# Quantised layer of a four-layer gated transformer: the pieces of its second quantisation follow one another on VectorE, with no maxima of the attention between

## The chip, the cores and the metric

The kernel runs on one core of a Trainium2 chip. The engines are TensorE (PE in the profile, with PEld for its weight loads), VectorE (DVE), ScalarE (ACT), GpSimd (POOL) and SyncE (SP, here only a DMA queue). The metric is the device time of one launch in microseconds, the median of several runs. Every time below is in microseconds unless it says ns.

## The reference, cut to what matters

Four layers, each an attention block over a context followed by a feed-forward block, both added to `x` through `tanh` gates. Only the pieces around the change are shown: the feed-forward of layer 1 (the quantised, "bit" layer), and the form of the attention of layers 1 and 2, which run beside it.

```python
def act_quant(x):
    scale = 127.0 / jnp.clip(jnp.max(jnp.abs(x), axis=-1, keepdims=True), 1e-05)
    q = jnp.clip(jnp.round(x * scale), -128.0, 127.0) / scale
    return x + jax.lax.stop_gradient(q - x)

def bitlinear(x, w, b):
    xq = act_quant(rmsnorm(x))          # first quantisation 128 wide, second 512 wide
    wq = weight_quant(w)
    return jnp.einsum('bsd,fd->bsf', xq, wq) + b

h = bitlinear(x, w1, b1)                # (rows, 512)
h = jax.nn.gelu(h, approximate=False)
return bitlinear(h, w2, b2)             # (rows, 128)

# attention, 16 heads of width 8, 256 queries and keys
scores = jnp.einsum('bhqd,bhkd->bhqk', Q, K) / sqrt(8)   # + adj and a mask (layer 1), mask (layer 2)
weights = jax.nn.softmax(scores, axis=-1)
out = jnp.einsum('bhqk,bhkd->bqhd', weights, V)

x = x + jnp.tanh(g_xattn[1]) * _L1_xattn_ref(_layernorm(x), ctx, ctx, ...)
x = x + jnp.tanh(g_ffn[1]) * _L1_ffn_ref(_layernorm(x), ...)
```

The batch is 8 sequences of 256 rows of 128.

## The kernel before, in words

The batch is cut into four turns of two sequences (512 rows, four tiles of 128 rows). Turns go in pairs, and the two turns of a pair are half a layer apart, so that an attention of one turn runs beside the feed-forward of the other. The quantised layer of the first turn of a pair runs beside the attention of layer 1 of the second turn, and that of the second turn beside the attention of layer 2 of the first. So there are four **stages** that hold a quantised layer: in order of time they are called A (beside attention 1), B (beside attention 2), C (beside attention 1) and D (beside attention 2).

Each engine's program is written as generators that yield due times, and `play` always takes the next piece of the generator whose due time is smaller, so that the numbers behind the `yield`s are what fixes the order of the instructions on an engine. They delay nothing on the chip: an engine issues its instructions in that fixed order and stops where a semaphore isn't there yet.

The attention is a row of **slots**, each with one half of four PSUM banks (two banks, used in turn). A slot of kind max on PE computes the scores of two heads (in attention 1 four matmuls L589 that add the bias and four L594; in attention 2 two L589 and four L594), and VectorE takes their row maxima (`maxima`, L1313, one TENSOR_REDUCE). PE may start a slot only when the slot two before has been read. There are sixteen maxima in a stage, numbered 0 to 15, eight for each sequence. After maximum 7 VectorE splits the eight values into two bf16 parts (L1319, L1320), PE transposes them (L604), ScalarE copies them out and SP puts them as extra rows under the queries (the shift), which the scores for the exponentials (L621) need.

The quantised layer's second quantisation takes the GELU's output `hh` (tile `rl`) on VectorE: the row maximum (L1547), the mean square (L1458), which POOL turns into a reciprocal root (`root`, L359), then `quantise`:

```python
yield at + gap
root(i)                       # waits for POOL, then L1462 to L1466: five steps on 128x4
...
yield at + 2 * gap            # L1470: four tiles of 128x512 times their factor
...
yield at + 3 * gap            # L1474: clip and round, 128x2048
...
yield at + 4 * gap            # L1476: back to integers in bf16, 128x2048, then "f1_qh"
```

PE transposes the result at due time 34 (L840, tile `ex`), ScalarE copies it out (L1134), PE multiplies by the second weights (L846), and VectorE adds it up at due time 47 (L1552). The slots of the attention are due every 1.3 from 18.0 on, those on VectorE 0.6 later. POOL computes the root at due time 22.0, and behind it the three parts of the next keys (L393 to L396).

Of the kernel before, what the change touches and what calls it, by code (L numbers as in the profile page):

```python
# [26 lines left out]
E0, F0 = 8, 512  # L27
# [103 lines left out]
def flamingo(nc, A, out, turns=TURNS):  # L131
# [4 lines left out]
    with ctx:  # L136
# [84 lines left out]
        hh = rl  # L221
        qf_ahead = ex[:, 0, :]
        kb = ex[:].rearrange("p j k -> p (j k)").bitcast(bf16)
        qh = kb[:, 0:NT * F0].rearrange("p (t f) -> p t f", t=NT)
# [33 lines left out]
        def bank(n, width=512):  # L258
            return ps[:, n, 0:width]
# [3 lines left out]
        def sem(name):  # L263
            if name not in sems:
                sems[name] = ctx.enter_context(nc.semaphore(name))
            return sems[name]

        def place(i, a):

            return 6 * (i // 2) + 2 * a + i % 2  # L270
# [5 lines left out]
        def of(name, i, per, n):  # L276

            return sem(f"{name}_{i % 2}"), per * (i // 2) + n
# [909 lines left out]
        def _(dve):  # L1188
# [42 lines left out]
            def root(i):  # L1231

                s = i % 2
                roots[s] += 1
                dve.wait_ge(sem(f"rstd_ready_{s}"), roots[s])
# [21 lines left out]
            def add_to_x(i, n, src, gate):  # L1257

                s = i % 2
                dve.scalar_tensor_tensor(x[s][:], src, gate, x[s][:], ALU.mult, ALU.add)\  # L1260
                   .then_inc(sem(f"x_done_{s}"), 1)
                dve.wait_ge(*of("x_done", i, 8, n))
# [8 lines left out]
            def query_parts(m, src, rest):  # L1271

                dve.wait_ge(*upto("qf", m, 1))
                if m:
                    dve.wait_ge(sem("q_stack"), 16 * HP * NSEG * m)
                step(dve.tensor_copy(qp[:, 0, :], src))
                step(dve.tensor_tensor(rest, src, qp[:, 0, :], ALU.subtract))
                step(dve.tensor_copy(qp[:, 1, :], rest))
                dve.tensor_tensor(qp[:, 2, :], rest, qp[:, 1, :], ALU.subtract).then_inc(sem("qp"), 1)
# [175 lines left out]
            def quantise(i, src, dst, F, n, at, gap, done):  # L1455

                s = i % 2
                dve.tensor_scalar(vare[s][:], cols[:, 0, :], 1.0 / F, EPS, ALU.mult, ALU.add)\  # L1458
                   .then_inc(sem(f"var_ready_{s}"), 1)
                yield at + gap  # L1460
                root(i)
                step(dve.tensor_tensor(cols[:, 2, :], cols[:, 1, :], rstd[s][:], ALU.mult))  # L1462
                step(dve.tensor_scalar(cols[:, 3, :], cols[:, 2, :], 1e-5, None, ALU.max))
                step(dve.reciprocal(cols[:, 4, :], cols[:, 3, :]))
                step(dve.scalar_tensor_tensor(cols[:, 5, :], cols[:, 4, :], 127.0, rstd[s][:], ALU.mult, ALU.mult))
                step(dve.tensor_scalar(cols[:, 6, :], cols[:, 3, :], wmean[:, n:n + 1], 1.0 / 127.0,  # L1466
                                       ALU.mult, ALU.mult))
                yield at + 2 * gap
                for t in range(NT):
                    ins = dve.tensor_scalar(src[:, t, :], src[:, t, :], cols[:, 5, t:t + 1], -128.0,  # L1470
                                            ALU.mult, ALU.max)
                step(ins)
                yield at + 3 * gap
                step(dve.tensor_scalar(src, src, 127.0, MAGIC, ALU.min, ALU.add))  # L1474
                yield at + 4 * gap
                dve.tensor_scalar(dst, src, -MAGIC, None, ALU.add).then_inc(sem(done), 1)  # L1476

            def next_norm(i, n):

                statistics(i, x[i % 2])  # L1480
                yield OVER[n] + 2.0
                normal(i, x[i % 2])
# [47 lines left out]
            def bit_layer(i):  # L1530

                s = i % 2
                yield 0.0
                dve.wait_ge(*of("xn_ready", i, 8, 4))
                step(dve.tensor_tensor(y[:], xn[s][:], xn[s][:], ALU.mult))
                dve.tensor_reduce(cols[:, 1, :], xn[s][:], AX.X, ALU.max, apply_absolute_value=True)
                step(dve.tensor_reduce(cols[:, 0, :], y[:], AX.X, ALU.add))
                yield from quantise(i, xn[s][:], qx, D, 0, 6.0, 0.0, "f1_qx")
                for t in range(NT):
                    yield 13.1 + t  # L1540
                    dve.wait_ge(sem("f1_h_ps"), NT * i + t + 1)
                    dve.scalar_tensor_tensor(hT[:, 0, t, :], bank(5 + t % 2), cols[:, 6, t:t + 1], W["l1_b1"][:],
                                             ALU.mult, ALU.add).then_inc(sem("f1_y"), 1)
                yield 20.0
                dve.wait_ge(sem("f1_gelu"), NT * (i + 1))
                dve.wait_ge(sem("f1_sq"), NT * (i + 1))
                step(dve.tensor_reduce(cols[:, 1, :], hh[:], AX.X, ALU.max, apply_absolute_value=True))  # L1547
                yield from quantise(i, hh[:], qh, F0, 1, 20.0, 2.6, "f1_qh")
                yield OVER[1]
                dve.wait_ge(sem("f1_o_ps"), i + 1)  # L1550
                for t in range(NT):
                    ins = dve.scalar_tensor_tensor(y[:, t, :], bank(7)[:, t * P:(t + 1) * P], cols[:, 6, t:t + 1],  # L1552
                                                   W["l1_b2"][:], ALU.mult, ALU.add)
                step(ins)
                add_to_x(i, 4, y[:], tg[:, 5:6])
                yield from next_norm(i, 1)
                yield OVER[1] + 7.0
                query_parts(place(i, 2), qf_ahead, ex[:, 1, :])
# [45 lines left out]
            def head_experts(i):  # L1604
# [56 lines left out]
                add_projected(i, 8, bank(5), W["l3_fbo"], 7, lg)  # L1661

            layers = (selu_experts, bit_layer, silu_experts, head_experts)
            for at, ff in order:
                play((attention(*at) if at[1] < 3 else class_attention(at[0])) if at else None,
# [223 lines left out]
```

## Time and profile before

| | |
|---|---|
| median of 3 runs | 1873.44 (1872.65 to 1873.51) |
| the profiled execution's own time | 1866.83 |
| its span, first to last instruction | 1864.8 |
| PE busy | 72% |
| VectorE busy | 53% |
| ScalarE busy | 41% |
| POOL busy | 21% |
| mean granted TensorE clock | 0.838 of 2.4 GHz |

The shares are means over stages with different limits. What a moved instruction is worth is read from the stage it stands in: which engine the others wait for there, and whether the chain that ended last runs through it. All times in rows are counted from the span's start.

### The profile page before, as it was taken

How to read it: one execution, taken by the hardware profiler on the slowest of the kernel's cores; microseconds unless marked ns; L12 is line 12 of the kernel's file. 1: busy time of each engine (PE TensorE's matmuls, PEld its weight loads, DVE VectorE, ACT ScalarE, POOL GpSimd, SP SyncE). 2: the span in 40 equal slices, each digit the busy share in tenths (PEclk: the TensorE clock that was granted, in tenths of full speed). 3: DMA queues.
4: the chain of work that ended last, by engine and by line, in shares of the span. 5: the costliest groups of instructions: out<-in, count | busy, mean ns of one | idle time of the engine just before them, and what ended most of it. 6: DMA issues, size and time to landing. Idle time of an engine off the chain costs nothing.

```text
span 1864.8 us, 21130 instructions
## 1 busy us (share of the span) xinstructions
PE 1351.1 (72%) x7792; PEld 666.1 (36%) x7836; DVE 992.7 (53%) x2268; ACT 757.2 (41%) x1106; POOL 397.4 (21%) x462
## 2 busy tenths in 40 slices
PE   3558979765758897857576797976575789786756
PEld 2324545441223444521212455544122344452111
DVE  2447547656764534452652763765676453445342
ACT  0035644521424162245367563443141416224635
POOL 4415021112021000024324502211202100001424
PEclk9869989877659898968679998998765989796959
DMA  8203122121021100012422312210102110002221
GB/s 255 71 18 67 42 68 53 40 51 17 2 34 18 18 1 1 1 38 83 67 63 52 68 47 62 52 46 18 17 4 32 22 15 2 1 1 45 69 67 58
DMA packets 49221, 78.57 MB, mean 42 GB/s; under 512 B 15056, under 2 KB 34272, under 8 KB 48496
## 3 DMA queue, kind: packets, MB, share of 16 engines
q0 software_dynamic: 18752, 34.69, 8.2%
q1 hardware_dynamic: 25616, 25.25, 7.0%
q10 hardware_dynamic: 4752, 17.30, 3.1%
q8 instruction: 62, 1.02, 0.2%
q14 instruction: 39, 0.32, 0.1%
HBM read 52.63 MB, written 2.10 MB: 29 GB/s over the span
## 4 chain that ended last, share of the span: by engine, by line
PE 50%; DVE 23%; issue 9%; ACT 8%; DMA 5%; POOL 4%; SPq 1%; another core or an unknown queue 0%; ACTq 0%; POOLq 0%; DVEq 0%
PE ps L775 6%; DVE nm L1313 6%; PE ps L791 4%; PE ps L640 4%; PE ps L589 4%; PE ps L886 3%; PE ps L942 3%; PE ps L876 3%; PE ps L931 3%; PE ps L888 3%; PE ps L594 2%; ACT hT L1176 2%; DVE pT L1332 2%; DVE acc L1451 2%; PE ps L621 2%
## 5 line engine op out<-in xcount | busy, mean ns | idle before, releaser
L1313 DVE TENSOR_REDUCE nm<-ps 128x4 f32<-128x1024 f32 x192 | 231.0, 1222 | 101.0 <-PE ps L594 99.9
L1176 ACT ACTIVATE hT<-ps,w_l_b 128x512 f32<-128x512 f32 x256 | 158.8, 684 | 105.2 <-PE ps L931 103.0
L359 POOL TENSOR_TENSOR rstd<-vare,mhalf 128x4 f32<-128x4 f32 x40 | 40.7, 1019 | 690.4 <-DVE vare L1246 606.3
L775 PEld LDWEIGHTS ps<-l_ring,hT 128*128 128x128 f32 x1152 | 154.3, 206 | 91.9 <-issue 91.2
L775 PE MATMUL ps<-l_ring,hT 128*128 128x128 f32 x1152 | 159.6, 291 | 36.3 <-DVE acc L1451 33.5
L1521 DVE SCALAR_TENSOR_TENSOR hT<-ex,rl 128x512 f32<-128x512 f32 x144 | 110.2, 776 | 128.9 <-ACT rl L1106 113.5
L791 PE MATMUL ps<-xT,l_ring 128*128 128x512 f32 x288 | 164.0, 660 | 17.4 <-DMA l_ring<-in_l_wio 9.3
L931 PE MATMUL ps<-ex,w1s 96*128 96x512 bf16 x256 | 104.9, 452 | 65.4 <-ACT hT L1176 45.4
L406 POOL DMA_DIRECT2D kS<-kp x144 | 80.9, 569 | 333.1 <-PE ps L621 332.8
L1054 ACT ACTIVATE pT<-ps 128x1024 f32<-128x1024 f32 x128 | 128.4, 1027 | 48.8 <-PE ps L621 47.6
L640 PE MATMUL ps<-pT,vA 128*32 128x256 f32 x1536 | 120.2, 440 | 37.1 <-ACT oT L1032 29.7
L1105 ACT ACTIVATE ex<-ps,l_exp_bias 128x512 f32<-128x512 f32 x144 | 98.8, 686 | 117.1 <-PE ps L791 116.4
L1656 DVE SCALAR_TENSOR_TENSOR rl<-ps,w_l_b,gate 128x512 f32<-128x512 f32 x64 | 48.0, 750 | 171.4 <-PE ps L942 148.9
L1054 ACT ACTIVATE pT<-pT 128x1024 f32<-128x1024 f32 x64 | 67.6, 1057 | 104.5 <-DVE pT L1332 104.2
L1153 ACT ACTIVATE ex<-ps,w_l_bias 128x512 f32<-128x512 f32 x64 | 44.0, 687 | 158.5 <-PE ps L886 158.1
L594 PE MATMUL ps<-kS,qS 48*128 48x256 bf16 x768 | 85.7, 309 | 30.1 <-issue 17.7
L1106 ACT ACTIVATE rl<-ps,w_l_bi 128x512 f32<-128x512 f32 x144 | 98.5, 684 | 0.0
L942 PE MATMUL ps<-hT,w_l_w 128*32 128x512 f32 x512 | 81.8, 715 | 15.6 <-DVE rl L1656 13.0
L589 PE MATMUL ps<-b1q,ident_b 128*128 128x512 bf16 x240 | 71.0, 421 | 29.7 <-DVE nm L1313 16.5
L1586 DVE SCALAR_TENSOR_TENSOR hT<-ps,w_l_bias,ex 128x512 f32<-128x512 f32 x64 | 47.9, 749 | 82.5 <-PE ps L888 72.9
L621 PE MATMUL ps<-qS,kS 50*128 50x256 bf16 x768 | 80.3, 295 | 16.0 <-ACT pT L1054 10.9
L538 PE MATMUL ps<-w_ident,xn 128*128 128x128 f32 x112 | 27.6, 393 | 88.5 <-DVE xn L1253 88.5
(266 smaller groups left out, 2154.4 us busy)
## 6 DMA issues: line engine op xcount, KB each, us to landing
l_ring<-in_l_wio ACTq DMA_DIRECT2D x33, 512.0 KB, 3.7
gate<-f_gate_rows POOLq DMA_DIRECT2D x64, 256.0 KB, 3.7
kS<-kp POOLq DMA_DIRECT2D x144, 64.0 KB, 4.2
qS<-qp SPq DMA_DIRECT2D x144, 64.0 KB
w_l_w<-in_l_w SPq DMA_DIRECT2D x3, 1024.0 KB
ex<-gate POOLq DMA_DIRECT2D x24, 128.0 KB, 4.9
pT<-in_l_wo SPq DMA_DIRECT2D x1, 2048.0 KB
m<-in_mask_q POOLq DMA_DIRECT2D x4, 512.0 KB, 4.3
```

Source lines behind the costliest of these rows:

```text
L589: pe.matmul(bank(sl + g), ident_b[:], part.rearrange("p t k -> p (t k)"), start=k == 0, stop=False, skip_group_check=True)
L594: last = pe.matmul(bank(sl + g)[:, qt * S:(qt + 1) * S], qS[row:row + KS, j, at:at + P], kS[row:row + KS, j, b * S:(b + 1) * S], start=not ...
L621: last = pe.matmul(bank(sl + g)[:, kt * S:(kt + 1) * S], kS[row:row + KX, j, at:at + P], qS[row:row + KX, j, b * S:(b + 1) * S], start=not ...
L640: last = pe.matmul(ps[32 * g:32 * g + VW, 4, w % 2 * S:(w % 2 + 1) * S], vA[:, 2 * b + kt, 2 * HP * jj + g, :], pT[:, (2 * w + g // HP) % ...
L775: last = pe.matmul(bank(7)[:, t * P:(t + 1) * P], hT[:, e % 2, fc, t * P:(t + 1) * P], wo[:, fc * P:(fc + 1) * P], start=fc == 0, stop=fc ...
L791: pe.matmul(bank(5 + n % 2), ring[:, k % RING, 0, fc * P:(fc + 1) * P], xT[s][:], start=True, stop=True).then_inc(sem("f0_in"), 1)
L931: pe.matmul(bank(5 + n % 2), w1s[:, ep * P:(ep + 1) * P], st3[0:KS3, 4 * a + h, :], start=True, stop=True).then_inc(sem("f3_in"), 1)
L942: last = pe.matmul(ps[32 * h:32 * h + 32, 7, :], W["l3_w2"][:, k % NEP, :], hid3[:, (4 * k + h) % 8, :], start=True, stop=True)
L1054: act.activation(pT[:, v % NPB, :], scores, ACT.Exp).then_inc(sem("p_ready"), 1)
L1176: act.activation(hid3[:, n % 8, :], bank(5 + n % 2), ACT.Gelu, bias=W["l3_b1"][:, ep:ep + 1])\
L1313: dve.tensor_reduce(nm[:, 2 * b:2 * b + 2, :, j].rearrange("p t g -> p g t"), ps[:, sl:sl + 2, :].rearrange("p g (t k) -> p g t k", t=2), ...
L1521: dve.scalar_tensor_tensor(hT[:, e % 2, fc, :], ex[:, n % 4, :], ALPHA, rl[:, n % 4, :], ALU.min, ALU.add).then_inc(sem("f0_h"), 1)
```

## The change

One number changes, the distance between the due times of the five pieces of the second quantisation: 2.6 becomes 0.0, so all five are due at 20.0. The first quantisation had 0.0 already.

```diff
@@ DVE, bit_layer @@
                 yield 20.0
                 dve.wait_ge(sem("f1_gelu"), NT * (i + 1))
                 dve.wait_ge(sem("f1_sq"), NT * (i + 1))
                 step(dve.tensor_reduce(cols[:, 1, :], hh[:], AX.X, ALU.max, apply_absolute_value=True))
-                yield from quantise(i, hh[:], qh, F0, 1, 20.0, 2.6, "f1_qh")
+                yield from quantise(i, hh[:], qh, F0, 1, 20.0, 0.0, "f1_qh")
                 yield OVER[1]
```

The order of PE, ScalarE, POOL and SP stays as it was. On VectorE the order changes in the four stages. This is VectorE in stage A before, from the mean square of the second quantisation on (`nm` takes the maxima of the attention, `cols`, `rl` and `ex` are the quantisation's):

```order
L1458 TENSOR_SCALAR vare<-cols 128x4
L1313 TENSOR_REDUCE nm<-ps 128x2x2 x2
L1462 TENSOR_TENSOR cols<-cols,rstd 128x4
L1463 TENSOR_SCALAR cols<-cols 128x4
L1464 RECIPROCAL cols<-cols 128x4
L1465 SCALAR_TENSOR_TENSOR cols<-cols,rstd 128x4
L1466 TENSOR_SCALAR cols<-cols,wmean 128x4
L1313 TENSOR_REDUCE nm<-ps 128x2x2 x2
L1470 TENSOR_SCALAR rl<-rl,cols 128x512 x4
```

The same place on VectorE with the change:

```order
L1458 TENSOR_SCALAR vare<-cols 128x4
L1462 TENSOR_TENSOR cols<-cols,rstd 128x4
L1463 TENSOR_SCALAR cols<-cols 128x4
L1464 RECIPROCAL cols<-cols 128x4
L1465 SCALAR_TENSOR_TENSOR cols<-cols,rstd 128x4
L1466 TENSOR_SCALAR cols<-cols,wmean 128x4
L1470 TENSOR_SCALAR rl<-rl,cols 128x512 x4
L1474 TENSOR_SCALAR rl<-rl 128x2048
L1476 TENSOR_SCALAR ex<-rl 128x2048
L1313 TENSOR_REDUCE nm<-ps 128x2x2 x6
```

The two maxima (numbers 2 and 3) that stood between the mean square and the wait for POOL's root are gone from there, and so are the two (4 and 5) behind the five small steps.

The end of the quantisation on VectorE in stage B, as a difference (lines with - are before, with + the change):

```order
 L1470 TENSOR_SCALAR rl<-rl,cols 128x512 x4
-L1313 TENSOR_REDUCE nm<-ps 128x2x2 x2
-L1319 TENSOR_SCALAR nmp<-nm 128x4x8
-L1320 SCALAR_TENSOR_TENSOR nmp<-nm,nmp 128x4x8
 L1474 TENSOR_SCALAR rl<-rl 128x2048
-L1313 TENSOR_REDUCE nm<-ps 128x2x2 x2
 L1476 TENSOR_SCALAR ex<-rl 128x2048
 L1313 TENSOR_REDUCE nm<-ps 128x2x2 x6
+L1319 TENSOR_SCALAR nmp<-nm 128x4x8
+L1320 SCALAR_TENSOR_TENSOR nmp<-nm,nmp 128x4x8
+L1313 TENSOR_REDUCE nm<-ps 128x2x2 x8
```

Eight maxima, numbers 2 to 9, and the two steps that split the first eight have moved behind L1476. In stages A and C it is the same eight.

## Rows read from the trace of the kernel before

**Rows 1.** Chain that ended last, stage A: start, duration, engine, tile and line.

```profile
447.80 2.29 DVE cols L1547
450.27 2.26 DVE nm L1313 x2
...
453.94 1.22 DVE cols L1466
...
463.12 2.37 DVE nm L1313 x2
465.54 1.89 PE ps L589 x4
```

**Rows 2.** The same chain, first and last piece in B and C.

```profile
547.64 2.26 DVE nm L1313 x2
...
562.92 1.04 PE ps L589 x2
...
1335.66 2.26 DVE nm L1313 x2
...
1351.36 1.04 PE ps L589 x4
```

**Rows 3.** Timeline, stage B: shift, last quantisation piece, transposes, first exponential's scores.

```profile
562.22 0.37 ACT L1042 ACTIVATE nmT<-ps 32x256 bf16<-32x256 bf16 x1 [17.18 <-PE ps L604]
...
562.78 1.22 DVE L1476 TENSOR_SCALAR ex<-rl 128x2048 bf16<-128x2048 f32 x1
...
565.94 0.60 PE L840 MATMUL ps<-ident_b,ex 128*128 128x128 bf16 x4
...
568.14 0.59 PE L616 MATMUL ps<-l_bias_k,ident_b 128*128 128x512 bf16 x2
```

**Rows 4.** Timeline: root and L1470 in stage A; first quantisation in stage D.

```profile
450.35 1.04 POOL L359 TENSOR_TENSOR rstd<-vare,mhalf 128x4 f32<-128x4 f32 x1 [21.35 <-DVE vare L1458]
...
457.45 1.67 DVE L1470 TENSOR_SCALAR rl<-rl,cols 128x512 f32<-128x512 f32 x4
...
1418.62 0.16 DVE L1462 TENSOR_TENSOR cols<-cols,rstd 128x4 f32<-128x4 f32 x1 [0.53 <-POOL rstd L359]
...
1419.43 0.23 DVE L1466 TENSOR_SCALAR cols<-cols,wmean 128x4 f32<-128x4 f32 x1
```

**Rows 5.** Timeline of PE: first matmuls of slots in stages A and B.

```profile
441.84 1.87 PE L589 MATMUL ps<-b1q,ident_b 128*128 128x512 bf16 x4 [6.04 <-DMA qS<-qp]
444.19 1.89 PE L589 MATMUL ps<-b1q,ident_b 128*128 128x512 bf16 x4
...
448.52 1.04 PE L589 MATMUL ps<-b1q,ident_b 128*128 128x512 bf16 x4
...
451.46 1.04 PE L589 MATMUL ps<-b1q,ident_b 128*128 128x512 bf16 x4 [1.58 <-DVE nm L1313]
...
452.75 1.04 PE L589 MATMUL ps<-b1q,ident_b 128*128 128x512 bf16 x4
...
543.84 0.60 PE L589 MATMUL ps<-l_bias_q,ident_b 128*128 128x512 bf16 x2
...
553.85 1.03 PE L589 MATMUL ps<-l_bias_q,ident_b 128*128 128x512 bf16 x2 [2.68 <-DVE nm L1313]
...
555.36 1.03 PE L589 MATMUL ps<-l_bias_q,ident_b 128*128 128x512 bf16 x2
```

**Rows 6.** Stretches: length, busy of each engine (instructions), granted clock, DMA.

```profile
466.00:471.00 5.00, 4.86 (x20) 1.49 (x20) 2.47 (x3) 0.10 (x1) 0.00 (x0) 0.50 0.01 3
...
563.00:567.00 4.00, 4.00 (x18) 1.00 (x18) 3.18 (x3) 0.42 (x1) 0.00 (x0) 0.50 0.02 4
...
1351.30:1356.00 4.70, 4.44 (x21) 1.61 (x23) 3.14 (x3) 0.24 (x1) 0.00 (x0) 0.64 0.01 3
```

**Rows 7.** The same view, stage A after the quantised layer, and stage B there.

```profile
492.00:531.00 39.00, 27.46 (x168) 13.73 (x168) 19.68 (x35) 12.33 (x16) 7.80 (x13) 0.54 0.34 39
588.00:600.00 12.00, 10.68 (x121) 4.53 (x124) 3.57 (x7) 7.44 (x8) 1.72 (x3) 1.00 0.04 10
```

## What the change does to the time, predicted

> **What bounds the kernel now.** PE is busy for 72% and VectorE for 53% of the span; that says nothing about the place of the change, so I went to the chain that ended last and followed it through stage A. From the row maximum of the quantisation (L1547, 447.80) it stays on VectorE without a break: maxima, small steps, maxima, and so on, until maximum 9 ends and PE starts the next slot at 465.54 [rows 1]. The reader is to see that this stretch of the chain has one colour: PE, which is waiting for a free half of PSUM, is not on it. I call **block** the time from the moment at which the mean square is out (the first maxima behind it start) to PE's start behind maximum 9. It is 465.54 - 450.27 = 15.27 in A [rows 1], and 562.92 - 547.64 = 15.28 in B, 1351.36 - 1335.66 = 15.70 in C [rows 2]; D reads like B, with 15.28. All four lie on the chain, so whatever lengthens a block should lengthen the kernel. Behind the block the chain is PE's, then it changes hands among PE, VectorE and ScalarE; I found no transfer on it until the next attention's queries, and these are themselves started by the work before, so nothing downstream stands ready to soak up a delay.
>
> **What the change might give: nothing that the chain sees.** It has the integers ready earlier. The one who takes them is PE (L840). In B, the tightest, L1476 ends at 562.78 + 1.22 = 564.00 and PE comes to L840 at 565.94, with no idle time noted in its row [rows 3]: PE got there late for its own reasons, 1.9 after the data was there. PE's order isn't changed, so data that is there still earlier buys nothing. I cost this side at zero.
>
> **What it costs, step by step.** The work on VectorE is the same; only idle time can be added.
>
> 1. *The wait for POOL's root.* Before, two maxima (2.26) covered it. POOL's root took 1.04, starting 0.08 after 450.27 [rows 1, 4]; with some 0.03 for the signal VectorE now stands still for 0.08 + 1.04 + 0.03 = 1.15. That this wait is real is seen in the first quantisation, where a shorter cover left 0.53 of it open [rows 4]. Cost 1.15 a stage, and I see no way for it to be less than 1.0.
>
> 2. *L1476 ahead of maximum 9.* Before, its 1.22 stood behind maximum 9, beside PE's next slot, where it cost nothing. Now it stands ahead. Its cover is gone: 1.22 a stage.
>
> 3. *PE's pace.* When VectorE turns back to the maxima, two halves of PSUM are full. The remaining six maxima must be made slot by slot, while before a piece of the quantisation gave PE time. VectorE needs 2.37 / 2 = 1.18 for one [rows 1]. In attention 1 PE needs 1.29 a slot at 2.4 GHz (451.46 to 452.75) and 2.35 at 1.2 GHz (441.84 to 444.19); in attention 2 1.51 at 1.2 GHz (553.85 to 555.36) and, from 0.60 for the two bias matmuls in place of 1.03, an estimate of 0.95 at 2.4 GHz [rows 5]. I played it: the third maximum starts 0.1 after the first one's end plus one slot, the others at the slower of the two. At 2.4 GHz this leaves VectorE idle for 0.35 and then about 0.15 to 0.2 a maximum in attention 1, together 1.3; in attention 2 some 0.5. At 1.2 GHz the six slots cost 1.06 more each in attention 1 (6.4 on top), and 1.6 on top altogether in attention 2.
>
> 4. *Which clock.* PE has filled both halves at about 450 in A and then waits for VectorE: root wait 1.15, five small steps 2.7 as before (453.94 + 1.22 less 450.27 + 2.26, the end of the first two maxima), L1470 1.7 [rows 1, 3, 4], L1476 and the equally large L1474 2.4, one maximum 1.2; so it stands still for some 9.5, to about 459.6. Before, its longest wait inside a block was 2.7. After an idle stretch of 6.04 PE ran at 1.2 GHz (L589 in 1.87 for four) and was back at 2.4 GHz (1.04) 6.7 later; even behind 2.68 it was slow [rows 5]. So I expect PE to come back slow in all four stages, and to speed up within two or three slots. I take two slow slots of six in attention 1: 2 x 1.06 = 2.1. In attention 2, whose slots are shorter, more of them fall into the slow spell: 1.1 of the 1.6. Without the slow spells the sum would be 2 x 2.1 + 2 x 1.1 = 6.4 smaller. The Trainium skill's page "TensorE: Matmul & The Clock Gate", Part 1, has the same direction: the slow clock is the default, activity lifts it, an idle stretch brings it back. By that rule, which speaks against this change, the 6.4 stands; the row of 441.84 agrees.
>
> 5. *What comes back.* Before, PE was slow just behind the block, on the chain: granted 0.50 from 466 to 471, 0.50 from 563 to 567, 0.64 from 1351.3 to 1356 [rows 6]. With the change PE comes to this stretch out of a dense run of slots and should be fast. Of 5.0 slow in A 1 - 1.29/2.35 = 45% return: 2.3. In C the slow part is (1 - 0.64) / 0.5 of 4.7 = 3.4, of which 1.5 return. In B and D, 4.0 x (1 - 0.95/1.51) = 1.5.
>
> 6. *POOL beside VectorE.* L1466 took 1.22 in the block and 0.23 in the first quantisation [rows 1, 4], because POOL was at the next keys' parts. With the change the small steps slide 1 earlier against POOL's, and L1470 comes beside POOL too. I leave the stalls as they were; the bounds are none (0.9 to 1.6 less a stage) and one more of a POOL step's length (about 1.1 more). The Trainium skill's page "SBUF — State Buffer", section "SBUF: two separate sides", says that VectorE (in a mode with two ports, or with two SBUF inputs) and GpSimd lock one pair of ports for a whole instruction. By it L1470, which had no POOL work beside it before, could be held once: 4 x 1.1 = 4.4 more in the sum.
>
> **The sum.** A: 1.15 + 1.22 + 1.3 + 2.1 - 2.3 = 3.5. C: the same costs, less the 0.43 by which its block was longer already, less 1.5: 3.8. B and D: 1.15 + 1.22 + 0.5 + 1.1 - 1.5 = 2.5 each. Together 12.3. Against the profiled execution's own 1866.83 that is 1879.1. That execution was 6.6 under the median of 1873.44; on the scale of the median I get 1885.7, say 1885.5, which is 0.64% slower.
>
> **The ends.** Low: PE fast at once in all four (no step 4) and all of step 5: A 1.4, C 1.7, B and D 1.4 each, 5.9. High: four slow slots in A and C, all slow in B and D, nothing back from step 5: A 7.9, C 7.5, B and D 4.5 each, 24.4; this asks for much at once, and I take 21 as the end. Step 6 puts 4 more or less on either. As times: 1877 to 1895.
>
> **Rivals.**
>
> *Slower by much more.* The maxima of the first sequence come late, and the shift with them. In B the first scores for an exponential (568.14) come 5.9 behind ScalarE's copy of the shift (562.22) [rows 3], and SP's transfer lies between. Both move with the block's end, but the split now stands four maxima before it in a run paced by PE, and the stretch behind it may be faster: by my hand-played slots 5.9 shrinks to 5.4, or 4.2 with a fast PE. How much of it the transfer needs no row says. A miss would take at most the 1.7 that the distance shrinks, 4 x 1.7 = 7 in all; on the high end of the clock (+21) that is +28: 1901. Chance 0.06.
>
> *No change (within 0.2%, 3.7).* This asks that the costs of steps 1 to 3 (3.7 in A and C, 2.9 in B and D, 13.2 in all) be met by what returns. Step 5 has 6.8 in all. With a cheap step 6 (some 1.5 a stage fewer, 6 in all) and no slow slots 13.2 - 6.8 - 6 leaves about 0: 1873 to 1877. It needs PE to be fast straight after 9.5 of idleness, against the row of 441.84. Chance 0.08.
>
> *Faster.* One mechanism: the clock in the second half of stages A and C. From 492 to 531 the granted clock is 0.54, while in stage B, at a like point, it is 1.00 [rows 7]. Of the 27.5 that PE is busy there 92%, 25, is at 1.2 GHz; at 2.4 GHz half, 12.6, would return if all of it lay on the chain, in both stages 25. If the dense run of slots carried PE into a fast second half, the kernel would end at 1885.5 - 25 = 1860. It ends faster than now by over 0.2% from 8 returned in each of A and C. Against it: between 471 and 492 lies work that the change doesn't touch, and B shows a high clock because its PE is busier there (10.7 of 12 against 27.5 of 39), not for what came before. Chance 0.05.
>
> *The forecast*, +4 to +21, has 0.81.
>
> **Chances.** What a measurement here can tell from no change is about 0.2%. Faster 0.05, same 0.07, slower 0.88. The range 1877 to 1895 leaves out the three rivals, 0.19 in all.
>
> **What the profile would show.** (a) In each stage VectorE idle about 1.15 ahead of L1462, released by POOL. (b) PE idle some 9 to 10 ahead of an L589, released by L1313, in place of several waits of up to 2.7. (c) Six maxima each with 0.1 to 1.2 of idle time ahead of them, released by L594. (d) L1476's end 6 to 8 earlier in its stage, with L840 where it was against PE's order. (e) A block of 18.5 to 21 in place of 15.3. (f) Granted clock low right behind the idle stretch and higher where it was 0.50. Wrong would be: L840 found waiting before the change for its data; a clock that doesn't fall; or a later wait, on a transfer, that shrinks by as much as the block grows.

## The result, and the profile after

The changed kernel takes 1891.37 in the median of 8 runs (1879.01 to 1895.56) against 1871.89 for the kernel before on the same chip (8 runs, 1868.95 to 1877.84). The ratio on record is 1.0086 with a 95% interval of 1.0061 to 1.0111: about 16 us slower, with 11 to 21 as its ends. (The two medians are 19.5 apart, a ratio of 1.0104, which is inside the interval too.) A second measurement (below) gave 1.0093, 1.0070 to 1.0116. The forecast was 1885.5 within 1877 to 1895.

The profiled execution has a span of 1888.7 against 1864.8. The shares of busy time are what they were, and nearly all that was added is idle time; VectorE's busy time rose by 4.0, from 992.7 (the page, busy us, share, instructions):

```profile
span 1888.7 us, 21162 instructions
...
PE 1357.4 (72%) x7836; PEld 670.5 (36%) x7836; DVE 996.7 (53%) x2268; ACT 757.2 (40%) x1106; POOL 397.1 (21%) x462
```

The block of stage A, in the timeline of the changed kernel (start, duration, engine, line, operation, in brackets the idle time before it and who ended it). It answers to [rows 1, 4, 5]:

```profile
448.68 0.17 DVE L1458 TENSOR_SCALAR vare<-cols 128x4 f32<-128x4 f32 x1
448.93 1.04 POOL L359 TENSOR_TENSOR rstd<-vare,mhalf 128x4 f32<-128x4 f32 x1 [21.51 <-DVE vare L1458]
...
450.00 0.55 DVE L1462 TENSOR_TENSOR cols<-cols,rstd 128x4 f32<-128x4 f32 x1 [1.15 <-POOL rstd L359]
...
450.62 1.15 POOL L394 TENSOR_TENSOR kf<-kf,kp 128x512 f32<-128x512 f32 x1
...
451.01 0.78 DVE L1465 SCALAR_TENSOR_TENSOR cols<-cols,rstd 128x4 f32<-128x4 f32 x1
451.83 0.65 DVE L1466 TENSOR_SCALAR cols<-cols,wmean 128x4 f32<-128x4 f32 x1
451.84 0.61 POOL L395 CAST kp<-kf 128x512 bf16<-128x512 f32 x1
452.51 2.64 DVE L1470 TENSOR_SCALAR rl<-rl,cols 128x512 f32<-128x512 f32 x4
452.53 1.15 POOL L396 TENSOR_TENSOR kp<-kf,kp 128x512 bf16<-128x512 f32 x1
...
457.59 2.35 DVE L1313 TENSOR_REDUCE nm<-ps 128x4 f32<-128x1024 f32 x2
458.87 1.89 PE L589 MATMUL ps<-b1q,ident_b 128*128 128x512 bf16 x4 [10.50 <-DVE nm L1313]
...
461.34 1.23 DVE L1313 TENSOR_REDUCE nm<-ps 128x4 f32<-128x1024 f32 x1 [1.40 <-PE ps L594]
...
463.53 1.04 PE L589 MATMUL ps<-b1q,ident_b 128*128 128x512 bf16 x4
...
470.32 1.04 PE L589 MATMUL ps<-b1q,ident_b 128*128 128x512 bf16 x4 [0.85 <-DVE nm L1313]
```

Four things are to be read here. VectorE stands still for 1.15 until POOL's root is there. Then its own steps are long where POOL works beside it: L1465 0.78 beside POOL's L394, L1466 0.65 beside the cast L395, and L1470 2.64 beside L396, where it was 1.67 [rows 4]. PE stands still for 10.50, comes back with 1.89 for four matmuls, which is 1.2 GHz, and VectorE waits 1.40 for it. From 463.53 PE is back at 2.4 GHz (1.04).

I measured each stage by two lengths: the block (end of L1458 to PE's first slot behind the shift's transposes) and **behind** (from there to ScalarE's copy of the second shift, L1042, where I stop: from there to B's L1458 it is 62.0 before and 62.0 after, and from C to D the same). Each is a difference of two rows of the timeline. In A after it is 470.32 - 448.85 = 21.47.

| | block A, B, C, D | sum | behind A, B, C, D | sum |
|---|---|---|---|---|
| before | 15.27, 15.28, 15.70, 15.28 | 61.5 | 20.10, 16.38, 18.74, 16.24 | 71.5 |
| after | 21.47, 20.18, 21.32, 20.16 | 83.1 | 17.22, 16.78, 17.20, 14.74 | 65.9 |

The blocks are 21.6 longer, what lies behind them is 5.5 shorter, net 16.1. The measured difference, 16 with 11 to 21 as its ends, agrees. The spans of the two profiled executions differ by 23.9, by 7.8 more; I come back to this at e9.

What came back behind the block is the clock. Stretches of the changed kernel (length, busy of PE, PEld, DVE, ACT, POOL, then the granted clock and DMA), behind the blocks of A, B and C, as in [rows 6]:

```profile
470.00:475.00 5.00, 4.68 (x38) 1.96 (x40) 3.18 (x4) 0.73 (x2) 0.00 (x0) 1.00 0.01 3
...
569.00:574.00 5.00, 4.29 (x18) 1.08 (x18) 3.04 (x3) 0.86 (x2) 0.00 (x0) 0.52 0.01 3
...
1371.00:1376.00 5.00, 4.39 (x34) 1.78 (x34) 3.18 (x4) 0.76 (x2) 0.00 (x0) 1.00 0.01 3
```

A and C are fast there (before 0.50 and 0.64), B is as slow as it was: PE was fast for the last two slots of B's block, waited 0.38, 0.65 and 0.85 for VectorE, and was back at 1.2 GHz at 569.71.

### The profile page after: what moved, and what is told of

Its sections match the earlier page's. It is cut to its first block, busy times and chain, and to the rows that moved or that the text cites. A ratio compares the mean times of both kernels' runs of the same rounds, so it can differ in the third digit from the quotient of the medians.

```text
span 1888.7 us, 21162 instructions
## 1 busy us (share of the span) xinstructions
PE 1357.4 (72%) x7836; PEld 670.5 (36%) x7836; DVE 996.7 (53%) x2268; ACT 757.2 (40%) x1106; POOL 397.1 (21%) x462
## 4 chain that ended last, share of the span: by engine, by line
PE 50%; DVE 21%; issue 10%; ACT 8%; DMA 5%; POOL 4%; SPq 1%; ACTq 0%; POOLq 0%; DVEq 0%
PE ps L775 6%; DVE nm L1313 5%; PE ps L791 4%; PE ps L640 4%; PE ps L589 4%; PE ps L886 3%; PE ps L942 3%; PE ps L876 3%; PE ps L888 3%; PE ps L931 3%; PE ps L594 3%; ACT hT L1176 2%; DVE pT L1332 2%; DVE acc L1451 2%; PE ps L621 2%
## 5 line engine op out<-in xcount | busy, mean ns | idle before, releaser
L589 PE MATMUL ps<-b1q,ident_b 128*128 128x512 bf16 x256 | 73.9, 416 | 39.4 <-DVE nm L1313 27.0
L621 PE MATMUL ps<-qS,kS 50*128 50x256 bf16 x768 | 79.7, 293 | 16.3 <-ACT pT L1054 11.2
```

Of the source, the lines that this page charges most:

```text
L589: pe.matmul(bank(sl + g), ident_b[:], part.rearrange("p t k -> p (t k)"), start=k == 0, stop=False, skip_group_check=True)
L621: last = pe.matmul(bank(sl + g)[:, kt * S:(kt + 1) * S], kS[row:row + KX, j, at:at + P], qS[row:row + KX, j, b * S:(b + 1) * S], start=not ...
```

## The experiments

Every kernel ran beside the kernel before on the same chip, with up to 12 times. All of them leave the work of the quantisation and the attention as it is; what some add is said. The table has their blocks and what lies behind, read as above; the ratios are to the kernel before, with their 95% interval. The last two columns set what the two lengths give (block plus behind, less that of before) beside what the ratio gives, in microseconds.

| kernel | ratio | block A, B, C, D | sum | behind, sum | by the stages | by the ratio |
|---|---|---|---|---|---|---|
| e1, root covered | 1.0017 (0.9999 to 1.0036) | 19.00, 17.75, 19.76, 17.74 | 74.3 | 63.9 | +5.2 | +3.2 |
| e2, last piece behind | 1.0042 (1.0025 to 1.0060) | 20.39, 18.53, 20.21, 18.42 | 77.6 | 66.0 | +10.5 | +7.9 |
| e3, PE filled, 36 | 1.0069 (1.0042 to 1.0095) | 20.99, 20.36, 20.79, 19.58 | 81.7 | 64.6 | +13.3 | +12.9 |
| e4, POOL behind | 1.0020 (0.9999 to 1.0041) | 19.70, 17.16, 19.45, 17.59 | 73.9 | 65.0 | +5.9 | +3.7 |
| e5, PE filled, 50 | 1.0030 (1.0012 to 1.0048) | 19.66, 18.40, 19.40, 18.41 | 75.9 | 66.3 | +9.1 | +5.6 |
| e6, before, POOL behind | 0.9934 (0.9909 to 0.9960) | 13.59, 13.59, 13.59, 13.60 | 54.4 | 70.9 | -7.7 | -12.4 |
| e7, one maximum between | 1.0017 (0.9998 to 1.0036) | 17.09, 16.86, 17.25, 16.86 | 68.1 | 68.0 | +3.1 | +3.2 |
| e8, e6 and PE filled | 0.9946 (0.9926 to 0.9966) | 13.59, 13.59, 13.59, 13.59 | 54.4 | 70.9 | -7.7 | -10.1 |
| e9, changed again | 1.0093 (1.0070 to 1.0116) | 20.99, 19.98, 21.34, 20.16 | 82.5 | 65.9 | +15.4 | +17.4 |

The stages of one profiled execution and the ratio agree within the intervals but for e5, whose 9.1 lies just above its upper end of 9.0; e1 to e5 all come out 0.4 to 3.5 lower by the ratio than by the stages, for which I have no reason.

My theory: the change costs idle time of VectorE (the root's wait, the last piece ahead of maximum 9, PE's pace, and PE's slow clock after a long stand). Its rivals were that one of these alone is the price, that the slow slots have nothing to do with idleness, and that the long steps beside POOL are long for a reason of their own.

### e1: two maxima cover the root's wait again

```diff
-                yield from quantise(i, hh[:], qh, F0, 1, 20.0, 0.0, "f1_qh")
+                yield from quantise(i, hh[:], qh, F0, 1, (22.6,) * 4, "f1_qh")
```

(`quantise` takes a tuple of four due times here, in e2 and in e7.)

> The changed kernel, but the quantisation's pieces behind the mean square are all due at 22.6: two maxima stand again between the mean square and the wait for POOL's root, and L1466, L1470, L1474 and L1476 still follow one another. My theory (idle time of VectorE: 1.15 for the root, 1.22 for L1476 ahead of maximum 9, and PE's pace, at a slow clock, for the maxima left over): the wait for the root is gone, four maxima instead of six must be made slot by slot, PE still stands still for 8 to 9 us and comes back slow. Block (mean square out to PE's start behind maximum 9) about 19.4 in A and C and 18.5 in B and D, against 21.5 and 20.2 of the changed kernel: 7 to 8 of the 16 us come back, time about 1880. Rival (the root's wait is all that matters of the order): 1.15 a stage, 4.6 in all, time about 1883.5. Rival (PE's long idle stretch alone): nearly nothing comes back, 1886 to 1888.

Measured 1875.44 against 1872.32. The blocks are 8.9 shorter in sum than those of the changed kernel, 19.0 and 19.8 in A and C and 17.7 in B and D, where I had expected 19.4 and 18.5. More came back than the 7 to 8 expected. PE still stands still and comes back slow (VectorE and PE in stage A):

```profile
455.94 1.21 DVE L1466 TENSOR_SCALAR cols<-cols,wmean 128x4 f32<-128x4 f32 x1
...
457.18 1.68 DVE L1470 TENSOR_SCALAR rl<-rl,cols 128x512 f32<-128x512 f32 x4
...
462.97 1.48 PE L589 MATMUL ps<-b1q,ident_b 128*128 128x512 bf16 x3 [6.87 <-DVE nm L1313]
...
464.93 1.89 PE L589 MATMUL ps<-b1q,ident_b 128*128 128x512 bf16 x4
```

So more than the root's 1.15 a stage (4.7 in all) came back. The rows of VectorE name most of the rest: behind two maxima L1470 is clear of POOL again and takes 1.68, and L1466 takes 1.21, both as before the change. The steps thus stand beside POOL's as they did before, which is worth 0.73 a stage, 2.9 in all (worked out under "Why the prediction was right"). That leaves 1.3 of the 8.9 for having two fewer maxima to make at PE's pace. The rival of the root alone (1883.5) and that of the idle stretch alone (1886 and more) are out.

### e2: the last piece behind maximum 9

```diff
+                yield from quantise(i, hh[:], qh, F0, 1, (20.0, 20.0, 20.0, 30.4), "f1_qh")
```

> The changed kernel, but L1476 alone is due at 30.4, behind maximum 9, where it stood before; the other four pieces stay together. My theory: its 1.22 goes back beside PE's next slot, the block shrinks by 1.2 a stage (20.2 in A and C, 19.0 in B and D), 4.9 in all, time about 1883; L840 isn't late for it. Rival (the integers are wanted earlier): PE waits at L840 and nothing is gained, 1888.

Measured 1880.05. The blocks shrink by 1.08, 1.65, 1.11 and 1.74, 5.6 in all against 4.9 expected. VectorE and PE in stage A:

```profile
467.88 1.22 DVE L1476 TENSOR_SCALAR ex<-rl 128x2048 bf16<-128x2048 f32 x1
...
468.02 1.04 PE L589 MATMUL ps<-b1q,ident_b 128*128 128x512 bf16 x4 [0.85 <-DVE nm L1313]
```

L1476 runs beside PE's slot again and costs nothing there; PE comes to L840 0.9 to 1.5 after its end in all four stages, so nobody waits for the integers even then. The ratio says 7.9 above before (4.7 to 11.2), the stages 10.5.

### e3 and e5: PE isn't left idle

Both put matmuls into the free bank 7 ahead of the slot at which PE stood still; their output is not used. e3 has 36, e5 50.

```diff
+                yield 22.5
+                for _ in range(50):
+                    pe.matmul(bank(7), ident_b[:], l2_bias_q[:].rearrange("p t k -> p (t k)"), start=True, stop=True)
                 yield 34.0
                 pe.wait_ge(sem("f1_y"), NT * (i + 1))
```

> The changed kernel with 36 matmuls 128x512 (bf16) into the free bank 7 ahead of the slot at which PE stood still for 10.5 to 11.6 us; their output is not used. My theory of the clock: PE comes back at 2.4 GHz, all six slots are made at VectorE's pace or PE's fast one (no 1.40 and 1.08 of idle time ahead of maxima), the block is 19.3 in A and C and 18.6 in B and D, about 2.1 and 1.6 less, and in B the stretch behind it is fast too: 7 to 9 us in all, time about 1880. Rival (the slow slots come from something else than idleness): slots stay at 2.36 and 1.51, no change, 1888. If the 36 take longer than PE's idle time (at a slow clock 15 us in place of 7.8) the kernel is slower than 1888.

Measured 1887.5: little, 3 less than the changed kernel both by the ratio and by the stages. But the matmuls were done too early. PE of e3 in stage A:

```profile
450.12 7.94 PE L833 MATMUL ps<-l_bias_q,ident_b 128*128 128x512 bf16 x35
...
461.09 1.62 PE L589 MATMUL ps<-b1q,ident_b 128*128 128x512 bf16 x4 [3.04 <-DVE nm L1316]
```

They ran at 2.4 GHz (0.22 each; the profile has a record of 35 of the 36) and left 3.04 of idle time. In the slot behind it PE fell back: its four matmuls take 1.62 and those of the next slot 1.83, where 1.04 is fast and 1.89 slow. In B 3.88 of idle time was left, and PE was slow from the first matmul on (1.03 for two). A miss of mine in the number of matmuls, and a finding: here 3.04 of idleness behind 7.9 of dense work was enough to lose the clock.

> As the kernel with 36 matmuls in PE's idle time, now with 50. With 36 PE still stood still for 3.0 (A) and 3.9 (B) us behind them, and came back slow all the same; 14 more take 3.0 at 2.4 GHz. My theory of the clock: now the gap is under 1 and the slots come at once at 2.4 GHz: block 19.3 in A and C and 18.7 in B and D (21.0, 20.4, 20.8, 19.6 with 36), the stretch behind it as with 36; time about 1880 against 1887.5. Rival (the slow slots don't come from idleness): blocks of 21 and 20 as before, 1887. If a stage's 50 last longer than VectorE's quantisation, that stage is worse by the excess.

Measured 1878.9. PE of e5 in stages A and B:

```profile
457.30 10.96 PE L833 MATMUL ps<-l_bias_q,ident_b 128*128 128x512 bf16 x49
468.10 1.03 PE L589 MATMUL ps<-b1q,ident_b 128*128 128x512 bf16 x4
...
554.68 10.96 PE L833 MATMUL ps<-l_bias_q,ident_b 128*128 128x512 bf16 x49
565.66 0.60 PE L589 MATMUL ps<-l_bias_q,ident_b 128*128 128x512 bf16 x2
...
566.79 0.60 PE L589 MATMUL ps<-l_bias_q,ident_b 128*128 128x512 bf16 x2 [0.20 <-DVE nm L1316]
```

All slots in the block are fast, and the blocks are 1.8 shorter in every stage (1.9 in C), 7.3 in all. The slow slots come from idleness; their price is 7.3. In A it is rather 2.1 than 1.8, since there the added matmuls end late and hold PE's slot back by 0.3: it starts 1.55 behind the start of the pair of maxima, where it is 1.28 in the three other stages. In B VectorE is now the slower one (PE waits 0.20 for it), so PE's pace costs nothing there once it is fast.

### e4 and e6: nothing of POOL beside the quantisation

POOL makes the next keys' parts only when the second quantisation is done; e4 is the changed kernel with this, e6 the kernel before.

```diff
                     yield 23.0
+                    if beside(i, a) == 1:
+                        pool.wait_ge(sem("f1_qh"), i + (a == 2) * 2)
                     key_parts(place(*after))
```

> The changed kernel, but POOL waits for the end of the second quantisation before it makes the parts of the next keys (L393 to L396 in these four stages), so nothing of POOL runs beside VectorE's pieces but the root. Theory (step 6, the two engines stand in each other's way): L1465, L1466 and L1470 fall from 0.78, 0.65 and 2.64 to 0.16, 0.23 and 1.67, the quantisation from 7.7 to 5.2, the block by 2.5 a stage, 10 us in all, time about 1878. Rival (these steps are long for a reason of their own, such as coming behind one another): no change, 1888.

Measured 1873.38, five under the number expected. Two steps of VectorE in stage A of e4, and later maxima with POOL's steps beside them (its lines are two further down):

```profile
455.57 0.16 DVE L1467 SCALAR_TENSOR_TENSOR cols<-cols,rstd 128x4 f32<-128x4 f32 x1
...
456.03 1.67 DVE L1472 TENSOR_SCALAR rl<-rl,cols 128x512 f32<-128x512 f32 x4
...
460.14 2.35 DVE L1315 TENSOR_REDUCE nm<-ps 128x4 f32<-128x1024 f32 x2
460.30 0.61 POOL L393 CAST kp<-kf 128x512 bf16<-128x512 f32 x1 [5.38 <-DVE ex L1478]
460.99 1.15 POOL L394 TENSOR_TENSOR kf<-kf,kp 128x512 f32<-128x512 f32 x1
```

0.16 and 1.67 in place of 0.78 and 2.64: the steps were long because of POOL. The two maxima beside POOL's steps take 2.35, as they do without them, so the moved work costs nothing where it now stands. From L1458's end to L1476's the quantisation takes 6.4 in place of 8.8; the sum of the blocks falls by 9.2. PE still stands still for 8.52 in A and comes back slow.

> The kernel before (gap 2.6) with POOL's next key parts held back until the second quantisation is done, in the four stages. Theory (the engines stand in each other's way in the kernel before too): L1462 falls from 0.77 to 0.16 and L1466 from 1.21 to 0.23, the block from 15.3 to 13.7, all of it on the chain: 6.4 us less, time about 1866, faster than both kernels. Rival (once VectorE has more time PE's slow slots are the bound in the block): 2 to 4 us less, 1868 to 1870. Rival (the change of POOL's place makes something later wait): same or slower than before.

Measured 1858.66 against 1872.88: faster than both kernels. VectorE and POOL of e6, stage A:

```profile
448.69 0.15 DVE L1464 TENSOR_TENSOR cols<-cols,rstd 128x4 f32<-128x4 f32 x1
...
449.49 0.23 DVE L1468 TENSOR_SCALAR cols<-cols,wmean 128x4 f32<-128x4 f32 x1
```

The small steps take 0.15 and 0.23 (0.77 and 1.22 before), the block is 13.59, 1.7 to 2.1 shorter. Of the 12.4 (0.66% of 1872.9) the blocks explain 7.2 and what lies behind them 0.5. The whole interval reaches from 7.5 to 17, so the 7.7 of the stages lies inside it. The other 4 or 5 have no place that I can name: the profiled execution is 10.2 shorter than that of before, but 3.8 of this lie ahead of stage A's L1458, where the two kernels do the same.

### e7: one maximum between two pieces

```diff
+                yield from quantise(i, hh[:], qh, F0, 1, (21.3, 22.6, 23.9, 25.2), "f1_qh")
```

> The changed kernel with the pieces 1.3 apart (due at 21.3, 22.6, 23.9 and 25.2): one maximum between every two pieces in place of none (changed) or two (before). My theory: the root's wait of 1.15 is covered by one maximum but for 0.1, L1476 is still ahead of maximum 9 (1.22), PE's longest idle stretch is that of one piece and one maximum, up to 4; with one slot made in it at a time it can stay slow, so that the four maxima left over cost 0.5 (fast) to 4 (slow). Block 17 to 19.5; time 1875 to 1881. Rival (the order has no price but the root's wait and L1476): 15.3 + 1.2 = 16.5 and, with the fast stretch behind it, a time at that of the kernel before or under it.

Measured 1874.74. Blocks of 16.9 to 17.3 and 68.0 behind give +6.6 - 3.5 = 3.1; the ratio says 3.2. The root's wait is covered, and PE is still fast behind a stand of 2.08 and slow behind the next, of 2.40 (timeline, stage A):

```profile
457.35 1.04 PE L589 MATMUL ps<-b1q,ident_b 128*128 128x512 bf16 x4 [2.08 <-DVE nm L1313]
...
461.11 1.89 PE L589 MATMUL ps<-b1q,ident_b 128*128 128x512 bf16 x4 [2.40 <-DVE nm L1313]
```

In the block it is a third of the way from the order before to the changed one, yet it is no better in time than e1 (the same ratio): its blocks are 6.2 shorter, but what lies behind them is 4.1 longer. The blocks are longer than the rival's 16.5; its time, that of the kernel before, isn't excluded, since the interval of the ratio (0.9998 to 1.0036) holds both.

### e8: e6, and PE filled in its short gaps

As e6, with four of e5's matmuls at each of 22.5, 25.1 and 27.7; their output is not used.

> The kernel before with POOL's key parts held back (1858.7, block 13.6) and, besides, four matmuls 128x512 into the free bank 7 at three places of the block where PE waits for VectorE (ahead of the slots of maxima 4, 6 and 8); their output is not used. Theory of the clock: PE stays at 2.4 GHz through the block and behind it, where without them the time from the block's end to the second shift is 18.8, 16.8, 18.6 and 16.8 against 17.2 and 14.7 at its best: up to 7 us less, time 1852 to 1857. Rival (four matmuls of 0.22, or 0.43 when slow, fill more than PE's gaps): block over 13.6 and no gain, 1859 to 1865.

Measured 1864.22, no gain over e6. Both my theory and the rival's long block failed. The block is the same 13.59: in it VectorE sets the pace whatever PE's clock is. Stage B, the block and right behind it (first e6, then e8):

```profile
539.70:553.30 13.60, 8.66 (x37) 1.68 (x38) 13.29 (x22) 0.37 (x1) 1.01 (x1) 0.59 0.00 0
553.30:557.30 4.00, 3.93 (x18) 1.08 (x18) 3.18 (x4) 0.27 (x1) 2.56 (x4) 0.50 0.02 4
```

```profile
553.50:567.00 13.50, 9.20 (x46) 2.45 (x46) 13.15 (x22) 0.37 (x1) 1.01 (x1) 0.85 0.00 0
567.00:571.00 4.00, 3.68 (x17) 1.08 (x18) 3.18 (x4) 0.02 (x1) 2.37 (x3) 0.50 0.02 4
```

The clock in the block rose from 0.59 to 0.85, but it is 0.50 right behind it either way, and what lies behind sums to 70.9 in both. In A there was nothing to raise: e6 had 1.00 in the block already. The clock only pays where PE is waited for.

### e9: the changed kernel once more

> The changed kernel once more, for a second profile and more times. Its profile was 23.9 above that of before, of which the four stages explain 16.2; the rest stood mostly in a stretch of layer 0's experts beside attention 1 (1245 to 1306) in which the change moves nothing. If that rest is a matter of the execution (the clock there), the four stages are again 15 to 17 longer in all, the rest changes size or sign, and the ratio stays at 1.008 to 1.009. If it belongs to the change, it is there again with 5 to 6.

Measured 1889.22, span 1888.3. The stages are 20.9 longer and 5.5 shorter, +15.4. At the start of A's block this execution was already 2.9 late where the first was 1.4 early. Between layer 0's second shift (1245.91 before) and the start of C's block, where the change moves nothing, it lost 3.3 and the first one 5.8.

Such stretches vary. From the end of "behind" in B to the start of C's block it is 756.4 before, 763.8 and 761.9 in the two of the changed kernel, 755.7 in e1, 765.5 in e3 and 760.2 in e8. In the part behind layer 0's second shift, up to ScalarE's L1115, the profile of before has 48.9, the shortest of all eleven profiles (50.2 to 54.8 in the others). So the yardstick was itself a quick execution: its 1866.83 lies 5.1 under the median of 1871.89, and the first profile of the changed kernel 0.7 under its own. That goes some way to explain the same sign both times, and it is worth 4.4 of the 7.8. What makes one execution lose time there is open.

## Why the prediction was right

The sign, the mechanism and the range held; one term, step 6, was left at nothing and wasn't. By its own steps, over the four stages:

| step | predicted | measured | from |
|---|---|---|---|
| 1 root's wait | 4.6 | 4.7 | 1.15 and 1.18, idle ahead of L1462 |
| 2 L1476 ahead of maximum 9 | 4.9 | 4.9, 5.6 | its 1.22 a stage; after less e2's blocks |
| 3 PE's pace, fast | 3.6 | 2.3 | what is left of e5's blocks without steps 1, 2 and 6 |
| 4 PE's slow slots | 6.4 | 7.3 | after less e5 |
| 6 POOL beside VectorE | 0 | 2.9 | L1458's end to L1476's: 2.40 saved by e4, 1.67 by e6, 0.73 a stage |
| C's longer block | -0.4 | -0.4 | [rows 2] |
| 5 back behind the block | -6.8 | -5.5 | 65.9 less 71.5 |
| sum | 12.3 | 16.1 | rounded |

The sum takes 4.9 for step 2; e2's 5.6 also has something of PE's pace in it. Step 3 is e5's 75.9 less 61.5 of before, less 4.7, 4.9 and 2.9, plus C's 0.4. It is a remainder, so the sum closes by construction. By stages it is about 1 in A and in C, where I had 1.3, and nothing in B and D, where I had 0.5: with a fast clock PE waits for VectorE there.

**What the profile shows** of the forecast's list: the root's wait is 1.15 to 1.18, and L1476's end comes 7.5 earlier from L1458 in A. PE stands still for 10.5 to 11.6, not 9 to 10, and the block is 20.2 to 21.5, not 18.5 to 21. Both are longer in part by step 6.

**The value of the integers being early** was rightly put at zero. L840 starts 13 to 15 after L1476's end, where it was 1.9 to 3.7 before. Being early was worth nothing, and e2 shows the other side: 0.9 to 1.5 of margin is enough.

**Step 4** named the right thing and e5 shows it. I gave attention 1 more of it (2.1) than attention 2 (1.1); it was 1.8 to 2.1 in the one and 1.8 in the other. In A two slots were slow, as I took it, in B four.

**Step 6** is the term that was mis-sized: I left it at zero with 1.1 a stage as its upper bound, and it was 0.73 (2.9 in all, most of the 3.8 by which the sum fell short). L1470 takes 0.97 more a stage. The five small steps together take 0.24 less than they did: L1466 and L1462 are stretched less (0.65 and 0.55 in place of 1.21 and 0.77), L1465 more (0.78 in place of 0.24). The reason was there in the step: L1470 would come beside POOL's L396. By the rule of the Trainium skill's page "SBUF — State Buffer", section "SBUF: two separate sides", one of the two engines is fully blocked for the whole of the other's instruction; the trace agrees, with 2.64 for L1470 in place of 1.67 beside a POOL step of 1.15. The page also says that whichever starts first gets the ports; that isn't what these records show, since L1470 is recorded 0.02 ahead of POOL's L396 and is the one that is stretched. I should have put the 4.4 into the sum and taken the small steps' relief off it.

**Step 5** failed in B. A returned 2.9, C 1.5 and D 1.5 (2.3, 1.5 and 1.5 were expected), B lost 0.4: the clock came up in the last slots of the block and was low again behind three waits of less than a microsecond each for VectorE. In the second execution B did get its return (14.74 behind it) and D did not (16.78). The short waits don't settle it: in e3's B PE waited 0.46, 0.65 and 1.07 at the same place and stayed at 2.4 GHz (14.52 behind it). So where the clock falls again differs from one execution to the next, and the runs don't show what decides it; the sum was 5.5 both times.

**The rivals.** None came. The granted clock in the second half of A and C stayed at 0.54 (493.9 to 532.9 and 1397 to 1436), as before, and no idle time for the shift's transfer stands ahead of the first exponential's scores in any of the four stages. The scale: 1885.5 was built on the profile's own time plus 6.6; in ratios the forecast was 1.0064 and the measurement 1.0086.

## What to carry to other kernels

In this kernel a long piece of work whose result nobody waited for, cut up and laid between the steps of a pipeline of two engines, hid three things at once: the time in which the other engine refills, a third engine's answer, and TensorE's fall to its slow clock. Before you make such a piece compact, look at the idle time ahead of the one who takes its result: here there was none, and being early was worth nothing. And look at what GpSimd does beside a stretch of VectorE that lies on the chain: moving 3.5 us of its work by one wait gave 0.66% here (0.4 to 0.9%), while none of the other orders of VectorE tried (e1, e2, e7) was faster than the order before.

## What the runs showed of the hardware

- TensorE at 2.4 GHz, after 7.94 of back-to-back matmuls and then 3.04 of idle time, fell to 1.2 GHz within the next slot (e3, A); with the gap closed it stayed at 2.4 GHz through the block (e5). After 2.08 of idle time it was still fast and after 2.40, one slot later, slow (e7, A). In the kernel before, in B, the first slot behind 2.72 of idle time (548.82) was fast and one behind 2.68 (553.85) slow. So the length of the last idle stretch alone doesn't decide.
- A two-input GpSimd step of 1.15 beside VectorE stretched a step of 0.16 to 0.78 and one of 0.23 to 1.21; of a run of four steps of 0.48 each the first took 1.46 beside it, and the run 2.64 in place of 1.67. A cast of 0.61 did it too (0.16 to 0.55, 0.23 to 0.65). In each case VectorE's step ended within 0.03 of GpSimd's, but for the run of four. Not every step is stretched: the reciprocal L1464 kept its 0.18 beside the same L394. Row maxima out of PSUM (1.18 each) kept their length beside GpSimd's steps (e4).
